# The last tile of each four in the rows stage, moved from DVE and ACT to ACT and POOL

**Profiler page.** One profiled execution on the slowest core, in us unless ns is written; L12 is line 12 of the kernel. 1 busy time (PEld: TensorE's weight loads), 2 busy tenths in 40 slices (PEclk: granted clock), 3 DMA queues, 4 the chain that ended last, 5 costly groups with the idle time before them and its releaser, 6 DMA issues.

```text
span 625.8 us, 25833 instructions; the slowest of 8 cores (622.8 to 625.8 us)
## 1 busy us (share of the span) xinstructions
PE 578.6 (92%) x10281; PEld 544.1 (87%) x10281; DVE 476.3 (76%) x1714; ACT 418.8 (67%) x1475; POOL 309.3 (49%) x653
## 2 busy tenths in 40 slices
PE   1997999999988977999999999999999999999964
PEld 1886888888877767999999999999999999999953
DVE  3768888888857997777777777777777877877785
ACT  6685878876746995545455454577777777777774
POOL 3586787776774441222222222255555455455453
PEclk9998999999999997999999999999999999999997
DMA  8610110010000000000000000000000000000005
GB/s 225 154 44 18 35 36 26 27 35 3 2 1 0 3 1 1 4 3 4 2 5 3 3 4 2 4 3 4 4 4 4 4 4 4 4 3 4 4 2 153
DMA packets 12410, 13.23 MB, mean 21 GB/s; under 512 B 1656, under 2 KB 11262, under 8 KB 12032
## 3 DMA queue, kind: packets, MB, share of 16 engines
q1 hardware_dynamic: 12288, 11.56, 6.8%
HBM read 9.20 MB, written 2.36 MB: 18 GB/s over the span
## 4 chain that ended last, share of the span: by engine, by line
PE 25%; issue 21%; POOL 12%; DVE 2%; POOLq 1%; ACT 0%
PE g L1456 13%; PE g L62 12%; POOL hid L1228 4%; POOL sums L1300 3%; POOL run L1319 3%; POOLq L77 1%; DVE inc L1655 1%; POOL part L1295 1%; PE g L1510 0%; DVE cpair L1565 0%; ACT sums L1402 0%; DVE hop L1574 0%; DVE cpair L1560 0%; DVE picked L1584 0%; DVE below L1664 0%
## 5 line engine op out<-in xcount | busy, mean ns | idle before, releaser
L1456 PE MATMUL g<-hop,whh 128*128 128x64 f16 x6000 | 199.5, 193 | 2.3 <-DVE hop L1570 1.8
L62 PE MATMUL g<-xr_words,wih 128*128 128x192 f16 (+3 forms) x2112 | 192.5, 244 | 2.0 <-PEq L106 2.0
L1456 PEld LDWEIGHTS g<-hop,whh 128*128 128x128 f16 x6000 | 189.0, 98 | 3.9 <-DVE hop L1570 2.3
L62 PEld LDWEIGHTS g<-xr_words,wih 128*128 128x128 f16 x2112 | 167.2, 98 | 2.2 <-issue 2.1
L1347 ACT ACTIVATE gi<-g 128x128 f32<-128x128 f32 x252 | 56.3, 275 | 100.4 <-PE g L1456 97.6
L1560 DVE SCALAR_TENSOR_TENSOR cpair<-gi 128x64 f32<-128x64 f32 x252 | 49.9, 226 | 71.3 <-ACT gi L1347 71.3
L1228 POOL TENSOR_TENSOR hid<-fo,tc 128x64 f32<-128x64 f32 x144 | 49.4, 364 | 104.8 <-ACT tc L1355 104.8
L1565 DVE TENSOR_TENSOR_SCAN cpair<-fo,cpair 128x128 f32<-128x128 f32 x252 | 93.2, 411 | 0.0
L1228 POOL TENSOR_TENSOR warm_h<-fo,tc 128x64 f32<-128x64 f32 x108 | 36.6, 357 | 114.6 <-ACT tc L1355 114.6
L1355 ACT ACTIVATE tc<-cpair 128x64 f32<-128x64 f32 x252 | 65.7, 261 | 30.7 <-DVE cpair L1565 23.8
L1350 ACT ACTIVATE fo<-g 128x128 f32<-128x128 f32 x252 | 73.9, 293 | 1.7
(11 more groups left out here) (180 smaller groups left out, 884.5 us busy)
## 6 DMA issues: line engine op xcount, KB each, us to landing
xc<-x SPq DMA_DIRECT2D x16, 256.0 KB, 2.6
out<-inc SPq DMA_DIRECT2D x9, 256.0 KB, 3.3
xr_words<-w_ih SPq DMA_DIRECT2D x1, 1024.0 KB
xr_words<-w_hh SPq DMA_DIRECT2D x1, 1024.0 KB, 8.9
wun_both<-w_spline SPq DMA_DIRECT2D x3, 256.0 KB, 5.6
rows<-txt SPq DMA_DIRECT2D x2, 256.0 KB, 8.4
ekT_both<-w_ih SPq DMA_DIRECT2D x1, 512.0 KB
squares<-w_qkv SPq DMA_DIRECT2D x1, 384.0 KB, 8.4
```

Of the source, the lines that this page charges most:

```text
L62: return pe.matmul(out[:, g, :, cols], wih[:, wp, kc, m, :], xr[:, xp, kc, l0:l0 + GROUP, k0 + cols.start:k0 + cols.stop], start=(opens an ...
L1456: last = pe.matmul(gates(s, half, m // 2)[:, m % 2, k, :], whh[:, part[0], kc, half * 4 + m, :], hop[:, par, part[1], kc, :], start=False, ...
```

**Starting point.**

| what | value |
|---|---|
| time, median of 3 | 628.26 us (627.64 to 659.39) |
| profiled execution | 627.74 us, span 625.8 us on the slowest core (622.8 to 625.8 us) |
| busy over the span | PE 92%, DVE 76%, ACT 67%, POOL 49% |
| rows stage, first and last row operation of DVE (L1103) | 189.5 and 231.6 us |
| DVE idle before L1103 in it | 3.6 us for POOL's rn (once), 3.4 us for PE (3 times) |
| ACT idle before wun L655 in it | 3.7 us for POOL's wshift, 0.45 us of that before the norm at 216.20 us |
| POOL TENSOR_SCALAR 128x256 f32 (L482), all 36 over the span | mean 1124 ns |
| POOL root of round j (L526, 1.01 us), starts | 193.35, 199.68, 203.50, 209.06, 214.88, 219.93, 225.52, 230.57, 234.26 us |

**Computes.**

```python
# --- tokenizer (early_fusion) ---
h = _L0_tok_ref(x, ...)                       # silu and sigmoid splines, two matmuls
h = jnp.concatenate([h, txt], axis=1)         # 4096 + 512 tokens of 256 features
# --- layer 0 (preln) ---
# linear attention: out = rmsnorm(out @ w_out + b_out, g_out); return out + x
h = h + _L0_attn_ref(_layernorm(h, axis=-1), ...)
# LSTM over all tokens, argmax gate, prefix and suffix sums
h = h + _L0_ffn_ref(_layernorm(h, axis=-1), ...)
return h

def rmsnorm(x, g):
    n = jnp.linalg.norm(x, axis=-1, keepdims=True)
    return x / jnp.maximum(n, 1e-12) * g * x.shape[-1] ** 0.5
def _layernorm(x, axis=-1, eps=1e-5):
    m = jnp.mean(x, axis=axis, keepdims=True)
    v = jnp.var(x, axis=axis, keepdims=True)
    return (x - m) / jnp.sqrt(v + eps)
```

**Change tried.** The last tile (t = 3) of each round is handled apart. DVE's row operations go in the order 2, 0, 1. After the first of them ACT copies the fourth tile of yg out of PSUM, scaled by rn, into a tile `scaled` (memory of `un`, no longer used), ahead of the norms of the round before. POOL adds it to the residual row, after wshift of the round before, and then norms the last tile of the round before (in place of ACT's fourth norm), ahead of the next rn. DVE takes the statistics of the last tile behind the low parts of round j - 3. PE's waits before the writes to the gate banks and before the transposes also take in the new semaphores.

```diff
@@ -192,6 +192,7 @@
         squares = sb("squares", [P, WIDE, E])
         wun_both = sb("wun_both", [P, 2, WIDE, E])
         wun = [wun_both[:, 0], wun_both[:, 1]]
+        scaled = [un[0][:, 0, :], un[1][:, 0, :]]
 
         wsp32 = wun_both[:].rearrange("p a t e -> p (a t e)")[:, 0:NB * HALVES * E]\
             .rearrange("p (j h e) -> p j h e", j=NB, h=HALVES)
...
@@ -527,6 +532,18 @@
                     pool.wait_ge(wrstd_ready, j + 1)
 
                     pool.tensor_tensor(wshift[j % 2][:], wminus[j % 2][:], wrstd[j % 2][:], ALU.mult).then_inc(wshift_ready, 1)
+                if 0 <= j + 1 < N:
+
+                    row = rows[:, (j + 1) * WIDE + WIDE - 1, :]
+                    pool.wait_ge(scaled_ready, j + 2)
+                    pool.tensor_tensor(row, row, scaled[(j + 1) % 2], ALU.add).then_inc(row_last, 1)
+                if j >= 0:
+                    last = WIDE - 1
+                    pool.wait_ge(wshift_ready, j + 1)
+                    reach(pool, wT_psum, j - 1)
+                    pool.tensor_scalar(wun[j % 2][:, last, 0:E - 1], rows[:, j * WIDE + last, 0:E - 1],
+                                       wrstd[j % 2][:, last:WIDE], wshift[j % 2][:, last:WIDE], ALU.mult, ALU.add)\
+                        .then_inc(wun_last, 1)
                 if j + 2 < N:
 
                     k = j + 2
@@ -535,6 +552,7 @@
                         .then_inc(rn_step, 1)
                     pool.wait_ge(rn_step, k + 1)
                     reach(pool, h1_ready, k - 1)
+                    reach(pool, scaled_ready, k - 1)
                     pool.tensor_tensor(rn[k % 2][:], sumsq[k % 3][:], root_expo[:], ALU.pow).then_inc(rn_ready, 1)
 
         @block.scalar
@@ -646,12 +664,18 @@
             act.activation(first_sig[:], ones[:, 0:1], ACT.Sigmoid)
             act.wait_ge(pad_set, 3)
             for j in range(-AHEAD, N + 1):
+                if 0 <= j + 1 < N:
+                    act.wait_ge(rn_ready, j + 2)
+                    act.wait_ge(row_first, j + 2)
+                    reach(act, row_last, j)
+                    act.activation(scaled[(j + 1) % 2], p_yg[1][:, chunk(1, E)], ACT.Copy,
+                                   scale=rn[(j + 1) % 2][:, WIDE - 1:WIDE]).then_inc(scaled_ready, 1)
                 if 0 <= j < N:
 
                     act.wait_ge(wshift_ready, j + 1)
                     act.wait_ge(wrstd_ready, j + 1)
                     reach(act, wT_psum, j - 1)
-                    for t in range(WIDE):
+                    for t in range(WIDE - 1):
                         ins = act.activation(wun[j % 2][:, t, 0:E - 1], rows[:, j * WIDE + t, 0:E - 1], ACT.Identity,
                                              bias=wshift[j % 2][:, t:t + 1], scale=wrstd[j % 2][:, t:t + 1])
                     ins.then_inc(wun_ready, 1)
@@ -831,6 +855,8 @@
             def out_rows(j, mat, dst, taken, done):
 
                 reach(pe, taken, j)
+                if taken is h1_ready:
+                    reach(pe, scaled_ready, j)
                 for t in range(WIDE):
                     mm = pe.matmul(dst[t // 2][:, chunk(t % 2, E)], qT_all[:, j * WC + t * P:j * WC + (t + 1) * P],
                                    mat[:], start=True, stop=True)
@@ -857,10 +883,12 @@
                     for n, work in enumerate(X_WORK):
                         if n == len(X_WORK) // 2:
                             pe.wait_ge(h1_ready, N)
+                            pe.wait_ge(scaled_ready, N)
                         x_matmul(pe, [bank[0:2], bank[2:4]], wih, xr, 0, work, early, True)
                 if j >= 1:
                     c = j - 1
                     pe.wait_ge(wun_ready, c + 1)
+                    pe.wait_ge(wun_last, c + 1)
                     reach(pe, xlo_ready, c - 1)
                     for h in range(HALVES):
                         for t in range(WIDE):
@@ -1098,20 +1126,24 @@
 
                     dve.wait_ge(rn_ready, j + 1)
                     dve.wait_ge(yg_psum, j + 1)
-                    for t in range(WIDE):
+
+                    for t, done in ((2, row_first), (0, None), (1, h1_ready)):
                         row = rows[:, j * WIDE + t, :]
                         ins = dve.scalar_tensor_tensor(row, p_yg[t // 2][:, chunk(t % 2, E)], rn[j % 2][:, t:t + 1], row,
                                                        ALU.mult, ALU.add)
-                    ins.then_inc(h1_ready, 1)
+                        if done is not None:
+                            ins.then_inc(done, 1)
                 if split:
                     xlo(j - 3, (0,))
                 if j < N:
                     dve.wait_ge(h1_ready, j + 1)
-                    for t in range(WIDE):
+                    for t in range(WIDE - 1):
                         dve.bn_stats(stats[:, t, :], rows[:, j * WIDE + t, :]).then_inc(wstat_a, 1)
                 if split:
                     xlo(j - 3, (1, 2, 3))
                 if j < N:
+                    dve.wait_ge(row_last, j + 1)
+                    dve.bn_stats(stats[:, WIDE - 1, :], rows[:, j * WIDE + WIDE - 1, :]).then_inc(wstat_a, 1)
                     dve.wait_ge(wstat_a, (j + 1) * WIDE)
                     for t in range(WIDE):
                         dve.bn_aggr(wmean[:, t, :], stats[:, t, :]).then_inc(wstat_b, 1)
```

More of the change, by code:

```diff
@@ L284, in token_phase @@
         h1_ready = sem("h1_ready")
+        row_first = sem("row_first")
+        scaled_ready = sem("scaled_ready")
+        row_last = sem("row_last")
+        wun_last = sem("wun_last")
         wstat_a = sem("wstat_a")
```

**Forecast.** The prediction took DVE and ACT, nearly full together, to bound the rows stage, with ACT fuller after the change; ACT's 9 x 0.22 = 2.0 us plus about 0.4 us in the last round gave 626.0 us, 80% between 623.9 and 628.6 us.

**Outcome.** New time over old: 0.9955, so close to no change.

The kernel after takes 625.51 us (median; the kernel before, run beside it, 628.1 us). The ratio is 0.9955, with a 95% interval of 0.9944 to 0.9966: a gain of 2.8 us, 0.45%. Executions and cores that one die disturbed in the second, slower state of the chip (639.6 us after, 659.39 us before, and two cores in the trace of the kernel with one DVE operation added) are left out of every ratio and of what is read from the traces.

A forecast was written before the change was run, and what follows sets the result against it.

The forecast's parts named there:

- both terms of the sum: Rows stage: ACT's saving of 9 x 0.22 = 2.0 us over nine rounds, plus about 0.4 us in the last round.
- The fuller engine after the change is ACT, which saves 0.22 us in each of nine rounds: Rows stage: ACT loses a 0.605 us norm, gains a copy sized at 0.387 us; nine rounds give 2.0 us.
- the copy fall into time in which ACT waits for the shift: ACT in the rounds: the new copy fits a wait of 0.45 us before one norm, so costs ACT little.
- The factor of nine: Rows stage: nine rounds run one behind the other before the scan, so each round's 0.22 us ACT saving counts.
- 0.4 us in the last round, where the shorter norm stands alone: Last round, ahead of the transposes: ACT's shorter norm stands alone and gains about 0.4 us.
- Nothing else moves: Outside the rows stage: the forecast sum held no term for any other part, such as the scan.
- 1.3 to 2.2 us more a round: POOL in the rounds: its new add and norm cost this beside 2 us already there, under the 5.05 us round.
- the other outcome that was weighed: Rounds: POOL's two operations, over 1.1 us each, delay DVE's next round about 0.3 us; end near 630.5 us; no chance given.
- The late statistics hide the add: Rounds: DVE reads the added row only behind the low parts, some 2.5 us after POOL could start, hiding the add.

**Why the prediction was right, and where its steps missed.**

The forecast was 626.0 us, by 9 x 0.22 us off the fuller engine, ACT, and 0.4 us in the last round. Measured are 625.51 us and a gain of 2.8 us. The total and the direction came out; but both terms of the sum were mis-sized, with errors that made up for each other, and one part of the gain was not foreseen. That the total fits so well is in part luck.

**The main cause.** In the rounds that carry high and low parts DVE and ACT were both near full (20.42 and 20.61 us busy of 21.51 us for four rounds), and the change relieves both: 20.01 us for the four rounds after. The nine rounds as a whole went from 44.6 to 42.8 us. It takes both moves. With only the norm moved from ACT to POOL the rounds took 43.5 us, DVE then being busy 98% of four full rounds. With only the add moved to POOL, its copy on ACT beside all four norms, they took 44.7 us, ACT then being busy for the whole of four full rounds. So the add is worth nothing while ACT still has its four norms, and 0.7 us (43.5 to 42.8 us) once it has three. One DVE operation of 0.476 us a round put back into the kernel after brought the rounds to 44.1 us, one ACT operation of 0.59 us a round to 44.7 us. The granted TensorE clock is 1.00 in all these rounds, so the clock has no part in it.

**"The fuller engine after the change is ACT, which saves 0.22 us in each of nine rounds": the engine held, the term was right by chance.** ACT is at 97% in full rounds and DVE at 94%. The copy took 0.578 us in the mean, not the 0.387 us of the squares, and ACT's total over the kernel didn't fall at all (418.8 and 418.9 us). The forecast also had the copy fall into time in which ACT waits for the shift (wshift, which its norms need). It does so only in every other round. Timeline of ACT's norms and copies in two rounds, kernel before (core 0), then after (core 2):

```profile
216.20 2.07 ACT L655 ACTIVATE wun_both<-rows,wshift,wrstd 128x255 f32<-128x255 f32 x4 [0.45 <-POOL wshift L529]
...
221.24 2.09 ACT L655 ACTIVATE wun_both<-rows,wshift,wrstd 128x255 f32<-128x255 f32 x4
...
226.84 2.07 ACT L655 ACTIVATE wun_both<-rows,wshift,wrstd 128x255 f32<-128x255 f32 x4 [0.44 <-POOL wshift L529]
```
```profile
215.17 1.58 ACT L679 ACTIVATE wun_both<-rows,wshift,wrstd 128x255 f32<-128x255 f32 x3 [0.28 <-POOL wshift L534]
...
219.62 0.72 ACT L671 ACTIVATE un<-g,rn 128x256 f32<-128x256 f32 x1
220.23 1.58 ACT L679 ACTIVATE wun_both<-rows,wshift,wrstd 128x255 f32<-128x255 f32 x3
...
225.34 1.58 ACT L679 ACTIVATE wun_both<-rows,wshift,wrstd 128x255 f32<-128x255 f32 x3 [0.24 <-POOL wshift L534]
```

Where ACT doesn't wait, its round is as long as before (5.04 and 5.06 us): the copy takes what the fourth norm gave back. Where it waits, the round fell from 5.60 to 5.11 us. Over four full rounds, counted from norm to norm (210.45 to 231.89 us before, 210.03 to 230.00 us after), ACT's busy time fell from 19.50 to 18.80 us, 0.17 us a round, where 0.22 us was counted. The round shortened by (21.51 - 20.01) / 4 = 0.38 us, since idle time of ACT went as well; DVE's busy time fell by (20.42 - 18.86) / 4 = 0.39 us.

The factor of nine was wrong too. Up to POOL's fourth root both kernels take 19.6 to 19.7 us. PE is busy 17.25 us of them before and 17.55 us after, DVE waits 6.7 and 7.1 us for rn and for PE, and after also 1.3 us for POOL's first add. The other five rounds gave 1.9 us. Nine rounds at 0.22 us and five at 0.38 us happen to be the same 2 us.

**"0.4 us in the last round, where the shorter norm stands alone": missed.** From the last variance to the first gate it took 9.0 us before and 8.9 us after, on the median core. The trace of after shows PE waiting 0.66 us for DVE's low parts of the round before, ahead of the last transposes. Timeline of PE, ACT and DVE there, kernel after, core 2:

```profile
231.81 3.78 DVE L1118 SCALAR_TENSOR_TENSOR xr_words<-turned,xr_words 128x432 f16<-128x432 f32 x8
...
233.31 1.58 ACT L679 ACTIVATE wun_both<-rows,wshift,wrstd 128x255 f32<-128x255 f32 x3
...
235.74 1.94 PE L895 MATMUL turned<-ident,wun_both 128*128 128x128 f32 x8 [0.66 <-DVE xr_words L1118]
```

The norms end at 234.9 us; the low parts end at 235.6 us, and they set the end. They did so before as well: on core 3 of the kernel before the four norms ended at 236.6 us and the low parts at 236.8 us. In both kernels the low parts end 3.9 us behind the start of the last variance, so a shorter norm could give nothing there.

**"Nothing else moves": missed.** It wasn't said, but the sum had no term for the scan, and the scan became 0.7 us shorter (360.8 to 360.1 us on the median core, 360.7 to 359.9 us on the quickest) with its code untouched. DVE of the kernel before pauses for 0.3 to 0.4 us at four fixed steps of the scan, with "issue" as the only cause the trace gives. The change takes nine DVE instructions out ahead of the scan, and what is left of the pauses is shorter, 0.16 to 0.23 us, and at most a step of 2.93 us instead of 2.79 us shows it. Nine one-column writes added in DVE's idle time, with the rounds left at 42.8 us, brought the scan back to 360.95 us and the pauses back to the same four steps. They added nothing else, and over all eight kernels the four pauses are there on every core with 1714 DVE instructions and on none with 1705; that shows the cause to be the number of DVE instructions ahead. In the kernel before an instruction packet on queue 14 starts 1.0 to 1.1 us after each of the four pauses begins, on every core. The Trainium skill, page "Runtime: NRT & Kernel Launch", section "Instruction fetch mechanics", says that an engine's instructions are streamed in fixed blocks by DMA and that crossing a block boundary is mostly hidden. The trace agrees as far as it goes: on core 3 of the kernel before, queue 14 carries 27 instruction packets between 245 and 600 us, and DVE pauses four times. By that reading the four pauses are boundaries that are not hidden. It rests on the packets beside them and was not tested by itself, and the trace doesn't tell which packets are DVE's.

**POOL: as estimated, at the low end.** 1.3 to 2.2 us more a round was the estimate; it is 0.73 + 0.58 = 1.31 us, and POOL still waits 0.8 to 1.0 us a round for DVE's variance. So the other outcome that was weighed, two POOL operations of over 1.1 us each that make every next rn late and the kernel end near 630.5 us, didn't come. (By its own terms, 0.3 us in each of nine rounds on top of 628.26 us, it would have been 631.0 us.) The mean of 1.124 us of an operation of this size over the whole span belongs to another stage. The Trainium skill, page "SBUF — State Buffer", section "SBUF: two separate sides", says that GpSimd and DVE share one pair of ports, which a DVE operation with two SBUF inputs holds for all of its length. In the rounds DVE's operations read PSUM and SBUF, or one tile; POOL's add stayed between 0.727 and 0.739 us there, which agrees; no run puts a DVE operation with two SBUF inputs beside it.

**"The late statistics hide the add": the add was hidden, but not by that.** With the statistics taken right behind the other three the kernel took 625.05 us and the rounds 42.7 us, the same. In a full round the added tile is there 2.15 us after DVE's first row operation, and the three other statistics end 2.76 us after it (2.82 and 3.52 us in the next one).

**What to carry to other kernels.**

Where two engines of a pipeline are both over 90% busy, moving work off one of them shows less than it takes away: here ACT relieved alone gave 1.1 us of the 5.4 us taken from it, DVE relieved with a copy added on ACT gave nothing, and both moves together gave 1.8 us. DVE relieved with nothing added elsewhere was not tried. Multiply a saving per round only by the rounds in which the relieved engine is the one waited for, and look at what else the end of the last round waits for. Before a difference under a microsecond is explained by the code that changed, compare the stages that did not change: a few instructions more or less can move pauses in a later loop.

**What the runs showed of the hardware.**

- DVE pauses of 0.32 to 0.38 us put down to issue come at the same four steps of the scan on all eight cores, in the four kernels with 1714 DVE instructions (nine of them the small writes, in one). The four kernels with 1705 have none there, only three shorter ones (0.16 to 0.23 us). In the kernel before an instruction packet of 0.01 MB starts some 1.0 us after each of the four begins.
- The same ACT operation, a 128x256 scaled copy out of PSUM, took 0.474 us at least and 0.742 us at most (kernel after, core 2). The long ones (0.66 to 0.74 us) stand directly behind ACT's writes of the high parts, in full rounds, and their records begin before those of the writes have ended (209.41 us against 209.94 us). So a part of the 0.74 us is overlap; from the start of such a copy to the start of the norm behind it, where that norm doesn't wait, 0.61 to 0.62 us passed.
- POOL's operations on these tiles were steady (kernel after, core 2): add of 128x256 f32 727 to 739 ns, scale and shift of 128x255 f32 572 to 583 ns.
